# Two projections and two scans: the products of output and projection weights made in slots of the projection, with the scan's first loads ahead of its last stores

### Which function is being tuned?

```python
def _mamba2(x, W_in, conv_w, conv_b, dt_bias, A_log, Dskip, norm_w, W_out):
    zxbcdt = x @ W_in.T
    z, xBC, dt = ...                       # 2048, 2304 and 32 columns
    dt = softplus(dt + dt_bias)
    xBC = silu(causal_conv_4taps(xBC) + conv_b)
    xs, Bm, Cm = ...                       # 32 heads x 64, 128 states
    # scan over the 2048 tokens
    state = state * exp(dt * A) + dt * B * x
    y = C @ state + Dskip * xs
    return rmsnorm(y * silu(z), norm_w) @ W_out.T

y_fwd = _mamba2(xn, fwd...)
y_bwd = flip(_mamba2(flip(xn, 1), bwd...), 1)
out = concatenate([y_fwd, y_bwd]) @ proj_W.T + proj_b
```

### What was edited?

The 32 units move into slots of the projection: 22 of them into the even slots 20 to 62, and 10 into the slots 63 to 72, one each. They use two banks, numbers 6 and 7, in turn; a unit waits until the last one in its bank is evicted. The load of proj_W's half is issued at slot 10 of GpSimd's program and the first four loads of W_out at slot 18, the rest as the units free their tiles. SyncE waits in slot 68 for the z stores and 29 of the 32 x stores of the direction, issues the scan's first six loads there, and only then the last x stores. That all stores have landed is waited for in the scan. Two pairs of small tiles change their place in SBUF. Calls to the old functions go from the programs of TensorE, VectorE and GpSimd (TensorE's is shown).

```diff
@@ -935,11 +935,11 @@
     xws = [R.tile(f"xw_stage_{i}", [128, 4 * 256], BF16) for i in range(3)]
     R = R2.rest()
     S16 = R.tile("state16", [128, D_INNER], BF16)
+    G16 = [R.tile(f"G16_{i}", [128, 128], BF16) for i in range(2)]
+    Btok = [R.tile(f"Btok_{i}", [128, 128], BF16) for i in range(2)]
     sqb = R.tile("square", [128, D_INNER], BF16)
     t1b = [R.tile(f"t1_{i}", [128, 512], BF16) for i in range(2)]
     tSb = [R.tile(f"tS_{i}", [128, 512], BF16) for i in range(2)]
-    G16 = [R.tile(f"G16_{i}", [128, 128], BF16) for i in range(2)]
-    Btok = [R.tile(f"Btok_{i}", [128, 128], BF16) for i in range(2)]
     yss = R.tile("yss", [128, 2], F32)
     yrs = R.tile("yrs", [128, 2], F32)
     IP, CV, DT = (pb[0], pb[1], pb[3], pb[4]), (pb[2], pb[5]), pb[6]
@@ -1000,8 +1000,18 @@
             scatter_pool(g, j)
         if d and j % 2 == 0 and j < 48:
             cast_pool(g, 192 + j // 2, 193 + j // 2)
-        if j == 40:
-            fold_start_pool(g, d)
+        if j == 10:
+            g.dma_start(bass.AP(pT, 0, [[NCH * D, 128], [D, 8], [1, D]]),
+                        bass.AP(projt[d].tensor, 0, [[D, 128], [128 * D, 8], [1, D]])
+                        ).then_inc(o_p, 16)
+        if j == 18:
+            g.wait_ge(s_du, d * 7 + 7)
+            for f in range(4):
+                g.dma_start(wmb[f][:], woutm[d][f]).then_inc(o_m[f], 16)
+        if j in FOLD_AT[2:26:2]:
+            f = FOLD_AT.index(j) // 2 + 3
+            g.wait_ge(o_f, 32 * d + 2 * (f - 3))
+            g.dma_start(wmb[f % 4][:], woutm[d][f]).then_inc(o_m[f % 4], 16)
 
     def wx_count(d, t):
 
@@ -1154,13 +1164,17 @@
                          bass.AP(src[i % 3], 0, [[4 * 256, 128], [256, 4], [1, 256]])
                          ).then_inc(sem[i % 3], 16)
 
-    def p_stored_sp(sp, d):
+    def x_stored(eng, d, done):
+        for r in range(3):
+            n = (32 * d + done + 2 - r) // 3
+            eng.wait_ge(s_xst[r], XST0 + 16 * n)
+            eng.wait_ge(s_xwt[r], 16 * n)
+
+    def p_stored_sp(sp, d, done=32):
+
         for r in range(4):
             sp.wait_ge(s_zst[r], 16 * 16 * (d + 1))
-        for r in range(3):
-            n = (32 * (d + 1) + 2 - r) // 3
-            sp.wait_ge(s_xst[r], XST0 + 16 * n)
-            sp.wait_ge(s_xwt[r], 16 * n)
+        x_stored(sp, d, done)
 
     def p_start_dve(v, d):
         lo = 0 if d == 0 else T
@@ -1242,41 +1256,30 @@
 
     o_p, o_m, o_f, o_fe = S("o_p"), [S(f"o_m{i}") for i in range(4)], S("o_fold"), S("o_fold_ev")
 
-    def fold_start_pool(g, d):
-        g.wait_ge(s_du, d * 7 + 7)
-        g.dma_start(bass.AP(pT, 0, [[NCH * D, 128], [D, 8], [1, D]]),
-                    bass.AP(projt[d].tensor, 0, [[D, 128], [128 * D, 8], [1, D]])
-                    ).then_inc(o_p, 16)
-        for f in range(4):
-            g.dma_start(wmb[f][:], woutm[d][f]).then_inc(o_m[f], 16)
-
-    def fold_pool(g, d):
-        for f in range(4, NINNER_CH):
-            g.wait_ge(o_f, 32 * d + 2 * (f - 3))
-            g.dma_start(wmb[f % 4][:], woutm[d][f]).then_inc(o_m[f % 4], 16)
-
-    def fold_pe(pe, d):
-        pe.wait_ge(o_p, 16 * (d + 1))
-        for n in range(32):
-            f, h = n // 2, n % 2
-            if h == 0:
-                pe.wait_ge(o_m[f % 4], 16 * (4 * d + f // 4 + 1))
-            if n >= 4:
-                pe.wait_ge(o_fe, 32 * d + n - 3)
-            for m in range(NCH):
-                i = pe.matmul(pb[n % 4][:], wmb[f % 4][:, m * 128:(m + 1) * 128],
-                              pT[:, m * D + h * 512:m * D + (h + 1) * 512],
-                              start=(m == 0), stop=(m == NCH - 1))
-            i.then_inc(o_f, 1)
-        pe.wait_ge(o_fe, 32 * (d + 1))
-
-    def fold_dve(v, d):
-        for n in range(32):
-            f, h = n // 2, n % 2
-            v.wait_ge(o_f, 32 * d + n + 1)
-            v.tensor_scalar(wf[:, f * D + h * 512:f * D + (h + 1) * 512], pb[n % 4][:],
-                            mnw[d][:, f:f + 1], None, ALU.mult).then_inc(o_fe, 1)
-
+
+    FOLD_AT = [20 + 2 * k for k in range(22)] + [41 + k for k in range(22, 32)]
+    FW = (pb[6], pb[7])
+
+    def fold_pe(pe, d, k):
+        f, h = k // 2, k % 2
+        if k == 0:
+            pe.wait_ge(o_p, 16 * (d + 1))
+            pe.wait_ge(s_df, d * 7 + 7)
+        if h == 0:
+            pe.wait_ge(o_m[f % 4], 16 * (4 * d + f // 4 + 1))
+        if k >= 2:
+            pe.wait_ge(o_fe, 32 * d + k - 1)
+        for m in range(NCH):
+            i = pe.matmul(FW[h][:], wmb[f % 4][:, m * 128:(m + 1) * 128],
+                          pT[:, m * D + h * 512:m * D + (h + 1) * 512],
+                          start=(m == 0), stop=(m == NCH - 1))
+        i.then_inc(o_f, 1)
+
+    def fold_dve(v, d, k):
+        f, h = k // 2, k % 2
+        v.wait_ge(o_f, 32 * d + k + 1)
+        v.tensor_scalar(wf[:, f * D + h * 512:f * D + (h + 1) * 512], FW[h][:],
+                        mnw[d][:, f:f + 1], None, ALU.mult).then_inc(o_fe, 1)
 
     s_xl = [S(f"s_xl{i}") for i in range(2)]
     s_xt, s_ost = [S("s_xt0"), S("s_xt1")], [S("s_ost0"), S("s_ost1")]
@@ -1415,6 +1418,8 @@
         gc = d * 16 + ki
         p = gc % 2
         a.wait_ge(s_yg, 4 * (gc + 1))
+        if ki == 0:
+            x_stored(a, d, 32)
         if gc >= 2:
             a.wait_ge(s_o, 2 * (gc - 1))
         a.activation(sqb[:], ygb[p][:], AF.Square, accum_out=yss[:, p:p + 1])
@@ -1492,6 +1497,8 @@
                 return t.ap([64, 8], [1, 64])
             return bass.AP(t, at, [[width, 128], [64, 8], [1, 64]])
 
+        if g == 4:
+            x_stored(v, d, 32)
         if ki:
             v.wait_ge(s_off, d * 60 + g - 3)
             v.wait_ge(s_dg, n - 1)
@@ -1550,6 +1557,8 @@
         for j in range(NX + 3):
             if j < NZ:
                 p_z_pe(pe, d, j)
+            if j in FOLD_AT:
+                fold_pe(pe, d, FOLD_AT.index(j))
             if j - 3 >= 8:
                 p_turn_pe(pe, d, j - 3)
             if j < NX:
@@ -1579,6 +1588,8 @@
         for j in range(NX + 3):
             if 0 <= j - 1 < NX:
                 p_conv_dve(v, d, j - 1)
+            if j - 1 in FOLD_AT:
+                fold_dve(v, d, FOLD_AT.index(j - 1))
             if j - 3 >= 8 and (j - 3) % 2:
                 p_xw_dve(v, d, j - 3)
             if j == 2:
@@ -1597,11 +1608,13 @@
                 p_z_sp(sp, d, j)
             if j - 3 >= 8 and (j - 3) % 2:
                 p_x_sp(sp, d, j - 3)
-        p_stored_sp(sp, d)
-        if d == 0:
-            sp.wait_ge(c_scat, 16 * 2 * NTT)
-        ssd_load_sp(sp, d, 0)
-        ssd_load_sp(sp, d, 1)
+            if j == NX - 4:
+
+                p_stored_sp(sp, d, 29)
+                if d == 0:
+                    sp.wait_ge(c_scat, 16 * 2 * NTT)
+                ssd_load_sp(sp, d, 0)
+                ssd_load_sp(sp, d, 1)
 
     def scan_pe(pe, d):
         ssd_start_pe(pe, d)
@@ -1633,9 +1646,9 @@
     def scan_sp(sp, d):
         if d:
             xg_load_sp(sp, 0)
-        sp.wait_ge(o_f, 32 * (d + 1))
         xt_load_sp(sp, d, 0)
         xt_load_sp(sp, d, 1)
+        p_stored_sp(sp, d)
         for k in range(16):
             if k + 2 < 16:
                 ssd_load_sp(sp, d, k + 2)
@@ -1986,12 +1999,10 @@
             fence(pe, "pe", 4)
             proj_pe(pe, 0)
             fence(pe, "pe", 5)
-            fold_pe(pe, 0)
             scan_pe(pe, 0)
             fence(pe, "pe", 6)
             proj_pe(pe, 1)
             fence(pe, "pe", 7)
-            fold_pe(pe, 1)
             scan_pe(pe, 1)
             fence(pe, "pe", 8)
             moe_pe(pe)
```

More of the change, by code:

```diff
@@ L2014, in _ @@
             fence(v, "dve", 5)
-            fold_dve(v, 0)
             scan_dve(v, 0)
@@ L2019, in _ @@
             fence(v, "dve", 7)
-            fold_dve(v, 1)
             scan_dve(v, 1)
@@ L2058, in _ @@
             fence(g, "pool", 5)
-            fold_pool(g, 0)
             scan_pool(g, 0)
@@ L2063, in _ @@
             fence(g, "pool", 7)
-            fold_pool(g, 1)
             scan_pool(g, 1)
```

### What did one profiled run look like?

One profiled execution on the slowest core, in us unless ns is written; L12 is line 12 of the kernel. 1 busy time (PEld: TensorE's weight loads), 2 busy tenths in 40 slices (PEclk: granted clock), 3 DMA queues, 4 the chain that ended last, 5 costly groups with the idle time before them and its releaser, 6 DMA issues.

```text
span 3540.5 us, 58811 instructions; the slowest of 8 cores (3515.5 to 3540.5 us)
## 1 busy us (share of the span) xinstructions
PE 3174.0 (90%) x19810; PEld 1548.6 (44%) x19810; DVE 1772.8 (50%) x2367; ACT 1750.1 (49%) x3191; POOL 397.7 (11%) x541
## 2 busy tenths in 40 slices
PE   4969999999999967997889898978998999999799
PEld 2323333334444443443455444434554555555444
DVE  5435565653464586765566566755664111111155
ACT  2758888833103035773677675727775223323211
POOL 2211130001001032200000001010000000000021
PEclk9979999999999968999999999999998999999899
DMA  8999574004435354864556469554334566665544
GB/s 183 167 147 114 74 91 60 13 1 72 84 63 90 67 147 122 194 155 116 140 144 168 118 116 173 146 130 158 143 120 140 220 245 219 247 242 212 215 131 149
DMA packets 229326, 489.98 MB, mean 138 GB/s; under 512 B 20400, under 2 KB 117168, under 8 KB 218672
## 3 DMA queue, kind: packets, MB, share of 16 engines
q0 software_dynamic: 73104, 259.18, 35.8%
q1 hardware_dynamic: 155936, 227.05, 20.3%
HBM read 490.50 MB, written 181.40 MB: 190 GB/s over the span
## 4 chain that ended last, share of the span: by engine, by line
PE 67%; DVE 8%; DMA 8%; ACT 7%; issue 5%; DVEq 2%; ACTq 1%; another core or an unknown queue 1%; SPq 1%
PE pair L1801 9%; PE pair L591 6%; PE pair L577 6%; PE pair L390 6%; PE pair L1338 5%; PE pair L351 4%; PE pair L376 4%; DMA yg<-y_rows 4%; PE pair L1018 3%; PE pair L1267 3%; PE pair L1833 3%; PE pair L1030 3%; PE pair L1815 3%; DVE conv_acc L1122 3%; ACT L L1409 2%
## 5 line engine op out<-in xcount | busy, mean ns | idle before, releaser
L508 ACT ACTIVATE Ebuf<-pair 128x1024 bf16<-128x1024 f32 x512 | 514.7, 1030 | 171.9 <-PE pair L378 170.9
L1801 PE MATMUL pair<-xgT,wset 128*128 128x384 bf16 x2304 | 391.7, 329 | 19.4 <-DVE geT L1926 18.1
L1122 DVE SCALAR_TENSOR_TENSOR conv_acc<-raw,convp,conv_acc 128x512 f32<-128x512 bf16 x432 | 323.4, 751 | 149.8 <-ACT raw L1090 122.4
L1926 DVE TENSOR_TENSOR geT<-silu,pair 128x384 bf16<-128x384 bf16 x144 | 78.5, 553 | 532.1 <-PE pair L1801 281.3
L390 PE MATMUL pair<-Ebuf,vnat 128*128 128x512 bf16 x1024 | 306.6, 380 | 2.5 <-DVE cev L456 0.9
L1801 PEld LDWEIGHTS pair<-xgT,wset 128*128 128x128 bf16 x2304 | 224.8, 99 | 169.9 <-issue 28.0
L1018 PE MATMUL pair<-wzb,xna 128*128 128x512 bf16 x1024 | 254.7, 394 | 48.2 <-ACT zst L1076 33.2
L1409 ACT ACTIVATE L<-pair,lbias 128x128 bf16<-128x128 f32 x1024 | 280.9, 409 | 3.7 <-PE pair L1303 1.0
L1030 PE MATMUL pair<-xna,wxb 128*128 128x512 bf16 x1152 | 275.5, 382 | 0.0
L1338 PE MATMUL pair<-wfold,yT 128*128 128x512 bf16 x1024 | 263.8, 406 | 0.0
L577 PE MATMUL pair<-xna,wfcb 128*128 128x512 bf16 x1024 | 224.2, 382 | 6.9 <-DMA wfcb<-wfc 6.3
(11 more groups left out here) (230 smaller groups left out, 4961.9 us busy)
## 6 DMA issues: line engine op xcount, KB each, us to landing
web<-we POOLq DMA_DIRECT2D x192, 256.0 KB, 32.9
wfcb<-wfc POOLq DMA_DIRECT2D x64, 256.0 KB, 3.8
wpjb<-wproj POOLq DMA_DIRECT2D x16, 1024.0 KB, 8.0
zs<-zst SPq DMA_DIRECT2D x128, 128.0 KB, 3.5
xs<-xs_stage SPq DMA_DIRECT2D x64, 256.0 KB, 3.0
xw<-xw_stage SPq DMA_DIRECT2D x64, 256.0 KB, 2.5
xwb<-xw SPq DMA_DIRECT2D x32, 512.0 KB, 3.8
xsb<-xs SPq DMA_DIRECT2D x32, 512.0 KB, 4.9
```

What stands on the lines that cost most here:

```text
L508: a.activation(Ebuf[g % 4][:], SC[g % 2][:], AF.Exp, bias=-12.0, scale=0.125).then_inc(a_exp, 1)
L1122: h = v.scalar_tensor_tensor(cacc[n % 2][:], src, w, cacc[n % 2][:], ALU.mult, ALU.add)
L1801: i = pe.matmul(bank[:, 0:TS], ws_[w][:, at:at + 128], xgT[j % 2][:, dc * TS:(dc + 1) * TS], start=(dc == 0), stop=(dc == NCH - 1))
```

### How long did it take before?

| what | value |
|---|---|
| time, median of 3 runs (lowest to highest) | 3549.67 us (3548.28 to 3558.45) |
| the profiled execution, its time | 3542.86 us |
| its span (slowest core, core 6) | 3540.5 us |
| spans of the eight cores | 3515.5 to 3540.5 us |
| TensorE matmuls busy | 3174.0 us (90%) |
| VectorE busy | 1772.8 us (50%) |
| ScalarE busy | 1750.1 us (49%) |
| GpSimd busy | 397.7 us (11%) |
| matmuls of the fold (both directions) in the chain that ended last | 3% of the span |

### Did it help?

Run time went down by 1.3%.

The changed kernel took 3502.8 us (median of 9 runs, 3496.84 to 3919.16), the kernel before 3548.57 us (10 runs). In some executions the cores of one half of the chip (0 to 3, or 4 to 7) ran at a lower granted clock and took longer, whatever the kernel; such executions are left out of every ratio, and such cores out of every figure read from traces or spans. The ratio is 0.9867, with a 95% interval of 0.9849 to 0.9886: 47 us faster (40 to 54), where 31 were forecast. The profile of the changed kernel is that of its slowest core, core 5, with a span of 3495.2 us.

The account below looks back on a forecast made before the run. It took TensorE to bound the full slots, and VectorE's convolution and the chain behind it the last slots. 3549.7 - 24 (end of projections) - 8 (transfers) gave about 3518 us; predicted 3519 us, range 3502 to 3538 us.

Parts of the forecast that it names:

- Full slots: In projection slots where TensorE is busy 80.00 of 80 us, 22 units cost 1.79 us each, 39.4 us in full.
- The end of the projection: In the last slots and before the scan, ten units and earlier SyncE loads fill idle time: 12 us per direction.
- The transfers: In the projections, the earlier projection weight load and rarer store requests cut z-store waits: 8 us for both directions.
- The strongest way to a slower kernel: Early 2 MB and added weight loads delay z stores and convolution weights 20 us per projection: about 3562 us; slower 0.05.

### Why was the prediction right in direction and too small?

**Main cause.** The changed kernel is 47 us faster (ratio 0.9867) because TensorE stands idle 38.4 us less in the two stages of projection and weight products, and because its matmuls there take 9.3 us less. The stages became 16.9 us (forward) and 30.8 us (backward) shorter, 47.7 us in all. Of the idle time 22.5 us is at the end of the projections, where units of the weight products (a unit is 8 matmuls) and SyncE's earlier loads fill it. The other 15.9 us is mostly waits for stores of z in the middle of the projection. Moving one 2 MB load shows most of that: this move alone, in the kernel before, took 13.3 us of idle time away and gave 15.6 us in all (ratio 0.9956).

**Full slots give nothing back.** The forecast charged the 22 units in full slots at 1.79 us each, as TensorE is busy 80.00 of 80 us there. This held: it is busy 80.00 of 80 us in the changed kernel too, and ten more units per direction, moved from the last slots into full ones, made the kernel 13 us slower.

**The end of the projection.** The forecast was 12 us per direction, 24 in all, from 18.5 us of idle time that ten units and SyncE's order could fill in part. Measured as idle time of the last 40 us and the seam (from the last convolution product to the scan's first exponential): from 20.6 to 9.6 us forward and from 21.1 to 9.6 backward, 22.5 us in all. With the ten units moved out of the last slots the stages were 13.0 and 14.8 us longer in two runs; with SyncE waiting for all stores before it issues the scan's loads, as before, 13.8; with both, 21.6. So the mechanism was right. That the total came so near is in part luck, as its parts did not: the holes ahead of the last convolution product were to give nearly all of their 5.4 us and gave 1.8 to 2.0, since TensorE now waits there for the eviction of units (eight waits, 3.9 us), while the seam gave 9.2 to 9.5 us where about 7.2 were counted (5.4 for SyncE and one unit). And the 5.4 us per direction put down to SyncE come only with the longer last slots. Put into the kernel before alone, its order gave 6.0 us for both directions instead of 10.8.

**The transfers: the step that failed.** The forecast said "I count 8 us for both directions" for the waits for z stores. It was the size that was wrong: TensorE's idle time ahead of the last 40 us fell from 11.8 to 9.2 us forward and from 22.1 to 8.8 us backward, 15.9 us. The trace had the place of it: in the window from 2110 to 2220 us TensorE was busy 93.83 of 110 us with the transfer engines at 0.95, and the 16 us of idle time in it were two waits, of 7.59 and 8.55 us. The forecast took 8 of the 21.8 us that TensorE waited for z in the backward projection. Both long waits went, 16.1 us, and the three short ones at its start, 5.6 us, stayed. The twelve added weight loads, for which it took something off, cost waits of 3.1 and 5.8 us for a load of W_out. With the 2 MB load of the projection weights moved and nothing else, ScalarE's waits for z stores in the backward stage fell from 32.9 to 16.0 us. So stores that SyncE issues are held up while a large load that GpSimd issued is under way. The Trainium skill says in "DMA: Bandwidth & Descriptors", section "Issuing engines are not separate DMA queues", that transfers started by ScalarE, SyncE or GpSimd all run on the same 16 DMA engines and interleave. This case's trace agrees: during the load these engines were busy throughout. What took away the last of these waits, the units in the slots or the earlier loads of W_out, stays open.

**A term that was left out: the clock.** The forecast put it at nothing, and 9.3 us of the gain is busy time. Around idle stretches the granted clock was low: 0.68 on average in the 15 us at the forward seam before, and the weight products behind it began with 24 matmuls in 7.22 us, 0.30 us each, where the other 232 took (57.29 - 7.22)/232 = 0.22 us each. The z products that followed the two long waits of the backward projection took 3.57 us for eight instead of 1.89. In the window from 2110 to 2220 us the granted clock went from 0.91 to 0.99 when the waits went. The Trainium skill has this in "TensorE: Matmul & The Clock Gate", Part 1: the clock has two levels, 1.2 and 2.4 GHz, set by how busy the engine has been. This case's trace agrees: 3.57 against 1.89 us is not far from a factor of two. Counted over both stages (medians of the eight cores), about 98 matmuls of 512 columns took 0.3 to 0.5 us until the next one, where the others take 0.22, and in the changed kernel about 62; that is 7 of the 9.3 us. A prediction that removes idle time of TensorE has to add what the slow matmuls behind it cost, here 9.3 us on 38.4. That the rest of the 9.3 us is the clock too is not shown, and no run isolates it.

**The strongest way to a slower kernel**, that the early load holds up z stores and weights by 20 us in each projection, did not happen: 3.1 and 5.8 us for a load of W_out is all that the traces show of it. (Its 40 us on top of 3518 us make 3558 us, not 3562.) The range began at 3502 us, and the ratio puts the time at 3501 (0.9867 x 3548.57). Against the 32 us that the forecast added up, the stages gave 47.7: 7.9 more from the transfers, 9.3 from the clock, 1.5 less from the end of the projections.

### What carries over to other kernels?

Independent matmuls that stand in a stage of their own are worth moving into the idle stretches at the end of a stage that another engine bounds, and little elsewhere: count the idle time of the last slots and of the fence, since full slots charge the full price. When a load is large, look at what the transfer engines do at the moment of its issue; moving it by thirty slots, alone, was worth a third of this gain. And when a wait of TensorE goes away, add the slow matmuls that stood behind it.

### What did the runs show of the hardware?

SyncE's issue of a transfer is not always short. Behind six loads of 512 KB issued in one go, two stores of 256 KB took 3.80 and 2.64 us to issue, where the median store took 0.37; on the eight cores and in both directions the longest such issue took 0.8 to 4.0 us. In the middle of the backward projection of the kernel before, with a 2 MB load under way and the transfer engines busy throughout, the longest issue of a z store took 14.5 to 16.6 us on the eight cores; with that load moved it took 7.1 to 9.7 us. So an engine that only issues transfers can be the last at a fence though it waits for no landing. Loads placed ahead of the last stores need a stretch behind them long enough to drain: with the same order of SyncE, slots of 2.9 us cost up to 3.8 us for a store issue in the kernel with no units in the last slots, and with slots of 4.1 to 4.4 us no store behind the loads took more than 0.51 us to issue.
